# Second layer: the first context, one group's value products and the first pass over the next input move to other slots

## The chip, the cores and the metric

The kernel runs on one core of one Trainium2 chip, as one launch. Its time is the device time in microseconds (us) of one execution; lower is better. A kernel's time is the median of its runs. TensorE (PE), VectorE (DVE), ScalarE (ACT), GpSimd (POOL) and SyncE (SP, which here only issues DMAs) each work through their own list of instructions in order, and wait for one another by semaphores.

## What is computed

The input is 32 batches of 384 tokens with 192 features (after the first stage has taken every second token). There are two layers; each adds an attention and a feed-forward part to the running value `h`. The change concerns only the second layer:

```python
def _L1_attn_ref(x, Wq, bq, Wk, bk, Wv, bv, Wo, bo):
    xq = fake_quant_sym8(x)              # one scale for the whole tensor, round, clip
    Q, K, V = (xq @ Wq + bq), (xq @ Wk + bk), (xq @ Wv + bv)   # 12 heads of 16
    logits = jnp.einsum('bhnd,bhmd->bhnm', Q, K)
    attn = integer_approx_softmax(logits)   # 2**floor(z) * (1 + frac(z)), z less its row maximum
    ctx = jnp.einsum('bhnm,bhmd->bhnd', attn, V)
    return ctx @ Wo + bo
...
h = h + _L1_attn_ref(_layernorm(h, axis=-1), ...)
h = h + _L1_ffn_ref(_layernorm(h, axis=-1), ...)   # 192 -> 768, gelu, 768 -> 192
```

## The kernel before

**Stages.** The first layer takes the first half of the time (until about 1570 us of the span). The second layer then runs as a software pipeline over the 32 batches. One `step(b, ...)` of every engine works on five batches at once: it weighs the values of batch b, forms the scores and row maxima of b + 1, queries and keys of b + 2, the quantised input of b + 3, projection, norm and the first feed-forward product of f = b - 1, and the second feed-forward product of e = b - 2. Steps 0 and 1 are written out, then a loop runs two steps at a time (even and odd use other buffers), and the last steps are written out again.

**Slots.** A step has 36 small units, one for each head and each of the three blocks of 128 queries. They are numbered n = 4 s + k: s counts nine groups from 0 to 8, k the four units of a group. A slot is written (s,k) here. In each slot PE issues two products that run side by side in other rows of the array: `shifted_scores` of batch b (L1933, scores less their maximum, transposed) and `scores` of b + 1 (L1911). ACT turns the first into weights (`weights`, L2122, out tile `big`), DVE takes the row maximum of the second (`maxima`, L2230, out tile `negmax`). Both results sit in two PSUM buffers that alternate, so PE's unit n waits until ACT and DVE are done with unit n - 2. After four units the weights are multiplied with the values (`weigh_values`, L1947, eight short f32 products in the trace). All other work is hung behind the units of certain slots, by `if k == ... and s == ...` in each engine's `step`; this hand-written order is what the change edits.

**What hangs around the change.**

- PE: behind (s,1), s > 0, `weigh_values` of group s - 1, then, by slot, `norm_transposes` (L1963 and L1966, at (5,1)), `ffn_in` 0 to 5 (L348, from (6,1) to (8,3)), `maxima_rows` (L1918). `norm_transposes` waits for DVE's `add_ffn` of the third block (`ho_ready`), for `scale_values` (`v1_ready`) and for `normalise` (`xn4_ready`). `ffn_out` (L1979) and the first `scale_values` product stand at (4,1) and (4,3).
- ACT: at (5,1) `split_high` (L2127, L2129, out tile `ffx`) copies the transposed norm, from (6,1) on `gelu` (L2135).
- DVE: the context of group block j (of three) is `context_inverse` (a transposition out of PSUM, L2239, and a reciprocal, L2241; it waits for three `weigh_values`), `context` (a multiplication, L2245), then POOL's `split_context` (L1824, L1826), then `turn_context` (a transposition, L2252), which `project_out` on PE (L1956) needs. `quantise` (L2202 to L2214) forms the integer input of b + 3: k = 0 normalises `h1` (name `h_even` in the rows) in three instructions, k = 1 and 2 scale, clip and round, k = 3 writes `qnat`, which `quant_transposes` reads in the next step.
- POOL: `maxima_parts` (L1798 to L1810), `add_bias` (L1780), `split` (L1787, L1789), and `statistics` (L1774, L1775), which copies the mean and the inverse deviation that `quantise` 0 uses.
- SP: `load_quant(b + 4)` (L1678) is the last DMA of a step and fills `h1` with the input that `quantise` of the next step reads.

Of the kernel before, what the change touches and what calls it, by code (L numbers as in the profile page):

```python
# [5 lines left out]
ALU = mybir.AluOpType  # L6
# [13 lines left out]
NT = 3  # L20
# [90 lines left out]
def tower(nc, x, w_a, w_b, we_a, we_b, w_down_e, wq_a, wq_b, w_down0, w_out1, w_o, consts, params, out):  # L111
# [16 lines left out]
    with ctx:  # L128
# [1543 lines left out]
        with nc.Block() as block:  # L1672
# [97 lines left out]
            def _(pool):  # L1770
# [57 lines left out]
                def step(b, attn, nxt, n2, n3, f):  # L1828
                    if attn:
                        maxima_parts(b, 1)  # L1830
                    if f is not None:
                        add_bias(f)
                    if n2:
                        split(b + 2, 0)
                    if f is not None:
                        split_context(f, 2)
                    if n2:
                        for i in range(1, 3):
                            split(b + 2, i)
                    if f is not None:  # L1840
                        deviation(f)
                    if attn:
                        split_context(b, 0)
                    if n3:
                        statistics(b + 3)
                    if nxt:
                        maxima_parts(b + 1, 0)
                    if attn:
                        split_context(b, 1)

                nc.gpsimd.partition_all_reduce(allmax[:], absmax[:, 0:1], P, RMAX).then_inc(allmax_ready.sem, 1)
                statistics(0)
# [9 lines left out]
                for i in range(3):  # L1862
                    split(1, i)
                maxima_parts(0, 0)
                step(0, True, True, True, True, None)
                with pool.Fori(1, B - 3) as b:
                    step(b, True, True, True, True, b - 1)
                for b in range(B - 3, B + 1):
                    step(b, b < B, b + 1 < B, b + 2 < B, b + 3 < B, b - 1)

            @block.tensor
            def _(pe):
# [110 lines left out]
                def step(b, par_, first, attn, nxt, n2, f, e):  # L1983
                    q0, q1 = par_, 1 - par_

                    for s in range(NS):
                        for k in range(4):
# [3 lines left out]
                                scores(b + 1, 1 - par_, s, k)  # L1991
                            if k == 1 and s == 0 and f is not None:
                                weigh_values(f, 1 - par_, NS - 1, False)
                            if k == 1 and s > 0 and attn:
                                weigh_values(b, par_, s - 1, first)
                            if k == 1 and s == 0:
                                if e is not None:
# [196 lines left out]
            def _(dve):  # L2194
                def quantise(b, k):

                    if k == 0:
                        dve.wait_ge(qx_landed.sem, qx_landed.nth(b))
                        dve.wait_ge(stat_ready.sem, stat_ready.nth(b))
                        dve.wait_ge(qnat_ready.sem, qnat_ready.before(b))  # L2200
                        for t in range(NT):
                            last = nc.vector.tensor_scalar(qx[:, t, :], h1[:, t, :], mvq[:, t, 0:1], rstdq[:, t:t + 1],  # L2202
                                                           ALU.subtract, ALU.mult)
                        last.then_inc(xq_ready.sem, 1)
                    if k == 1:
                        dve.wait_ge(xq_ready.sem, xq_ready.nth(b, 1))
                        nc.vector.tensor_scalar(qx[:], qx[:], qinv[:], 127.0, ALU.mult, ALU.min).then_inc(xq_ready.sem, 1)
                    if k == 2:
                        dve.wait_ge(xq_ready.sem, xq_ready.nth(b, 2))
                        nc.vector.tensor_scalar(qx[:], qx[:], -128.0, ROUND, ALU.max, ALU.add).then_inc(xq_ready.sem, 1)  # L2210
                    if k == 3:
# [75 lines left out]
                def add_ffn(e, par_, t, q):  # L2287
# [2 lines left out]
                        dve.wait_ge(out_stored.sem, out_stored.before(e))  # L2290
                    nc.vector.tensor_tensor(ho[:, t, :], Q[q][:, 0:D], h4[par_][:, t, :], ALU.add).then_inc(ho_ready.sem, 1)

                def step(b, par_, first, attn, nxt, n3, f, e):
                    q0, q1 = par_, 1 - par_
                    for s in range(NS):
                        for k in range(4):
                            if nxt:
                                maxima(b + 1, s, k)
                            if k == 3 and s == 0 and f is not None:
                                context_inverse(f, 1 - par_, 2, False)  # L2300
                            if k == 1 and s == 1 and f is not None:
                                context(f, 2, False)
                            if k == 3 and s == 1 and e is not None:
                                add_ffn(e, par_, 0, q0)
                            if k == 1 and s == 2 and f is not None:
                                turn_context(f, 2, False)
                            if k == 3 and s == 2 and f is not None:
                                add_attention(f, 1 - par_, 0, q0)
                            if k == 1 and s == 3 and f is not None:
                                add_attention(f, 1 - par_, 1, q1)  # L2310
                                norm_statistics(f, 1 - par_)
                            if k == 3 and s == 3:
                                if attn:
                                    context_inverse(b, par_, 0, first)
                                if e is not None:
                                    add_ffn(e, par_, 1, q0)
                            if k == 1 and s == 4:
                                if attn:
                                    context(b, 0, first)
                                if nxt:  # L2320
                                    scale_values(b + 1, 1 - par_, 0, q1)
                            if k == 3 and s == 4:
                                if attn:
                                    turn_context(b, 0, first)
# [6 lines left out]
                            if k == 3 and s == 5:  # L2331
                                if f is not None:
                                    split_low(f, q0)
                                if n3:
                                    quantise(b + 3, 0)
                            if k == 1 and s == 6 and n3:
                                quantise(b + 3, 1)
# [6 lines left out]
                            if k == 3 and s == 7 and n3:  # L2344
                                quantise(b + 3, 2)
                            if k == 1 and s == 8 and n3:
                                quantise(b + 3, 3)
# [7 lines left out]
                for k in range(4):  # L2355
# [5 lines left out]
                for k in range(3):  # L2361
                    quantise(1, k)
                dve.wait_ge(qT_psum.sem, qT_psum.nth(0))
                quantise(1, 3)
                dve.wait_ge(ones_ready.sem, ones_ready.nth(0))
                scale_values(0, 0, 0, 0)
                scale_values(0, 0, 1, 1)
                for s in range(NS):
                    for k in range(4):
                        maxima(0, s, k)  # L2370
                    if s < 3:
                        quantise(2, s)
                    if s == 3:
                        dve.wait_ge(qT_psum.sem, qT_psum.nth(1))
                        quantise(2, 3)
# [97 lines left out]
```

## Time and profile before

| | |
|---|---|
| median of 3 runs | 2822.33 us (2818.13, 2822.33, 2822.34) |
| profiled execution, its own time | 2818.38 us |
| span of the profiled execution | 2816.6 us |
| PE busy (whole span) | 2417.3 us, 86% |
| DVE busy | 1995.3 us, 71% |
| ACT busy | 1378.2 us, 49% |
| POOL busy | 1374.3 us, 49% |
| two steps of the loop (SP's L1682 starts at 2004.64 and again at 2076.63) | 71.99 us |

The span runs from the first to the last instruction; about 2 us of the execution's own time lie outside it. A row of the timeline gives the start (us from the span's start), the duration, engine, line, operation, out tile and in tiles, and a count when equal instructions follow each other; in brackets stands how long the engine was idle before it and who released it. Ends of matmuls are modelled: products issued one behind the other overlap in the rows, so a group's length is read from its start to the start of what follows. The rows come from one even step, which starts at about 2001 us, and from others that are named.

### The profile page before, as it was taken

The numbers are of one execution on the slowest core, as the hardware profiler recorded it, in microseconds if no ns is written. First come the engines' busy times: TensorE is split into PE (matmuls) and PEld (weight loads), VectorE is DVE, ScalarE is ACT, GpSimd is POOL, SyncE is SP. The second block draws the span as 40 slices with busy tenths as digits, with TensorE's granted clock in tenths as the row PEclk, the third lists the DMA queues.
The fourth block names the chain that finished last, engine by engine and source line by source line (L and its number), as shares of the span: only waits on it lengthen the run. The fifth ranks groups of instructions, "written<-read, shape, count | busy, mean of one in ns | idle before, by whom it ended". The sixth has DMA issues, their size and how long they took to land. (4 is left out here: it accounts for less than half of the span.)

```text
span 2816.6 us, 61887 instructions
## 1 busy us (share of the span) xinstructions
PE 2417.3 (86%) x16840; PEld 1548.0 (55%) x16841; DVE 1995.3 (71%) x5613; ACT 1378.2 (49%) x2800; POOL 1374.3 (49%) x2193
## 2 busy tenths in 40 slices
PE   4699999999999967999900179999999999999998
PEld 3578887878888745777600024444444444444444
DVE  4678888888888732333358478888888888888883
ACT  2333333333433312444323147676666667676664
POOL 1466767777676744666657423333333333333321
PEclk9899999999999988999955579999999999999999
DMA  4354343443334324555468222222222222222210
GB/s 141 96 135 105 96 102 103 100 105 101 105 96 102 92 72 128 136 129 137 120 213 279 90 74 75 76 76 74 73 76 76 74 77 73 77 77 77 76 50 18
DMA packets 389597, 280.49 MB, mean 100 GB/s; under 512 B 205248, under 2 KB 350688, under 8 KB 389408
## 3 DMA queue, kind: packets, MB, share of 16 engines
q1 hardware_dynamic: 363424, 238.63, 32.0%
q0 software_dynamic: 26112, 41.13, 4.5%
q8 instruction: 28, 0.46, 0.1%
q14 instruction: 33, 0.27, 0.0%
HBM read 105.46 MB, written 133.27 MB: 85 GB/s over the span
## 5 line engine op out<-in xcount | busy, mean ns | idle before, releaser
L2122 ACT ACTIVATE big<-ps,cst 128x384 int32<-128x384 f32 x1152 | 602.6, 577 | 220.5 <-PE ps L1933 218.1
L2230 DVE TENSOR_REDUCE negmax<-ps 128x1 f32<-128x384 f32 x1152 | 580.7, 545 | 139.8 <-PE ps L1911 135.4
L348 PE MATMUL ps<-ffx,wa_hi 128*128 128x384 f16 x1152 | 379.1, 330 | 7.5 <-DVE h L1165 5.2
L1947 PE MATMUL ps<-big 128*32 128x384 f32 x2304 | 246.8, 500 | 0.5 <-ACT big L2122 0.4
L938 ACT ACTIVATE silu<-ps 128x384 f32<-128x384 f32 x192 | 94.1, 490 | 264.1 <-PE ps L348 263.8
L810 PE MATMUL ps<-wdown,gu 128*128 128x192 f32 x1152 | 203.7, 328 | 1.8 <-DVE pos_odd L1136 1.1
L1454 DVE TENSOR_TENSOR gu<-ps,stacks 128x512 f32<-128x512 f32 x56 | 58.8, 1049 | 198.7 <-PE ps L1331 198.7
L348 PEld LDWEIGHTS ps<-ffx,wa_hi 128*128 128x128 f16 x1152 | 112.7, 98 | 147.6 <-issue 82.5
L810 PEld LDWEIGHTS ps<-wdown,gu 128*128 128x128 f32 x1152 | 189.8, 191 | 2.4 <-issue 1.2
L348 PE MATMUL ps<-ffx,wb_hi 128*128 128x384 f16 x576 | 188.8, 328 | 0.0
L348 PE MATMUL ps<-ffx,wb_lo 128*128 128x384 f16 x576 | 188.8, 328 | 0.0
L348 PE MATMUL ps<-ffx,wa_lo 128*128 128x384 f16 x576 | 188.8, 328 | 0.0
L1911 PE MATMUL ps<-stacks 48*128 48x384 f16 x576 | 166.6, 343 | 20.7 <-DMA stacks<-parts_scratch 13.3
L1933 PE MATMUL ps<-stacks 64*128 64x384 f16 x576 | 159.3, 331 | 16.8 <-ACT big L2122 11.6
L1798 POOL TENSOR_SCALAR nmf<-negmax 128x24 f32<-128x24 f32 x64 | 17.0, 266 | 320.2 <-DVE negmax L2230 320.2
L1877 PE MATMUL ps<-id,qnat 128*128 128x128 f16 x192 | 17.2, 229 | 181.4 <-DVE qnat L2214 180.8
L1933 PE MATMUL ps<-gu 64*128 64x384 f16 x576 | 157.4, 331 | 14.0 <-ACT big L2122 13.3
L1911 PE MATMUL ps<-gu 48*128 48x384 f16 x576 | 160.5, 332 | 0.3 <-DVE negmax L2230 0.2
L1343 PE MATMUL ps<-wdown_e,gu 128*128 x896 | 156.4, 328 | 2.4 <-issue 2.4
L1343 PEld LDWEIGHTS ps<-wdown_e,gu 128*128 128x128 f32 x896 | 150.2, 192 | 10.6 <-issue 2.7
L1310 POOL DMA_INDIRECT routed_y_scratch<-hid,owner_even x112 | 108.1, 965 | 63.3 <-issue 27.5
L1824 POOL CAST cx<-qd 128x192 f16<-128x192 f32 x96 | 32.9, 343 | 216.3 <-DVE qd L2245 216.3
(356 smaller groups left out, 6277.2 us busy)
## 6 DMA issues: line engine op xcount, KB each, us to landing
big<-routed_y_scratch SPq DMA_DIRECT2D x32, 576.0 KB, 5.0
h_scratch<-h SPq DMA_DIRECT2D x48, 288.0 KB, 4.7
x16a_scratch<-xh SPq DMA_DIRECT2D x32, 288.0 KB, 2.3
h2r<-h_scratch SPq DMA_DIRECT2D x32, 288.0 KB, 4.8
base_scratch<-h SPq DMA_DIRECT2D x32, 288.0 KB
big<-base_scratch SPq DMA_DIRECT2D x32, 288.0 KB, 3.0
h_even<-h_scratch SPq DMA_DIRECT2D x32, 288.0 KB, 2.7
parts_scratch<-decay SPq DMA_DIRECT2D x96, 96.0 KB, 1.8
```

The lines of the kernel that those rows point to most:

```text
L348: last = nc.tensor.matmul(out_, w, a, start=i == 0, stop=i == len(terms) - 1)
L810: last = nc.tensor.matmul(D3[:, t, 0:D], gu[:, j, cols(t)], wdown0[:, j, :], start=j == 0, stop=j == HS0 - 1)
L938: nc.scalar.activation(silu[:, i % 2, :], G[i % 2][:, 0:N], ACT.Silu).then_inc(silu_ready.sem, 1)
L1310: nc.gpsimd.indirect_dma_start(yt_dram[:, :], to, y_tile[p][:, c, :], None).then_inc(y_sent[p].sem, 16)
L1343: last = nc.tensor.matmul(Y4[:, t, 0:D], h_tile[p][j][:, cols(t)], wdown_e[:, bass.ds(e + j, 1), :], start=j == 0, stop=j == 1)
L1454: nc.vector.tensor_tensor(fourth(h_tile[p][0]), by_token(UT[p]), by_token(s_tile[p][0]), ALU.mult).then_inc(hid1_ready.sem, 1)
L1824: nc.gpsimd.tensor_copy(cx16[:, :, 0:DH], c32).then_inc(cx_split.sem, 1)
L1911: nc.tensor.matmul(S[n % 2], st_[r, h // 2, cols(s % NT)], st_[r, NG + h // 2, :], start=True, stop=True).then_inc(s_psum.sem, 1)
L1933: nc.tensor.matmul(T[n % 2], st_[r, NG + h // 2, cols(s % NT)], st_[r, h // 2, :], start=True, stop=True).then_inc(sT_psum.sem, 1)
L1947: last = nc.tensor.matmul(ct[k * 32:k * 32 + 32], v1[par_][m][:, at:at + 2 * DH], pT[(4 * s + k) % 12].bitcast(F32), start=m == 0, stop=m ...
L2122: nc.scalar.activation(pT[n % 12], T[n % 2], ACT.Relu, scale=LOG2E * BITS, bias=cst[:, K_QSC:K_QSC + 1]).then_inc(p_ready.sem, 1)
L2230: nc.vector.tensor_reduce(negmax[:, s % NT, h % 2, h // 2:h // 2 + 1], S[n % 2], AX.X, ALU.max, negate=True).then_inc(max_ready.sem, 1)
```

## The change

- DVE: `context_inverse(b, 0)` moves from (3,3) to (5,1), `context(b, 0)` from (4,1) to (6,1), `turn_context(b, 0)` from (4,3) to (6,3). Those of block 1 move from (6,3), (7,1), (7,3) to (7,1), (7,3), (8,3).
- DVE: the three instructions of `quantise` 0, which stood together behind (5,3), become three steps of one instruction each at (0,1), (1,1), (1,3). The three passes behind them move from (6,1), (7,3), (8,1) to (6,1), (7,1), (8,1). All six places are in one table, `QUANT`.
- PE: `weigh_values` of group 4 moves from (5,1) to (5,3), so it stands behind `norm_transposes` and two more pairs.
- POOL: `statistics` is done for b + 4 at the end of the step instead of for b + 3 in its middle, and `split_context(b, 0)` stands behind `maxima_parts(b + 1, 0)`. The loop is one step shorter, one more step is written out.
- DVE, before the first step: the input of batch 2 is quantised in six steps instead of four; 40 semaphore increments instead of 32 stand ahead of the second layer's code (`fill`).

No instruction of arithmetic is added or dropped.

```diff
@@ gpsimd @@
-                    if attn:
-                        split_context(b, 0)
-                    if n3:
-                        statistics(b + 3)
                     if nxt:
                         maxima_parts(b + 1, 0)
                     if attn:
+                        split_context(b, 0)
                         split_context(b, 1)
+                    if n4:
+                        statistics(b + 4)
...
+                statistics(3)
                 step(0, True, True, True, True, None)
-                with pool.Fori(1, B - 3) as b:
+                with pool.Fori(1, B - 4) as b:
@@ tensor @@
-                            if k == 1 and s > 0 and attn:
+                            if s > 0 and k == (3 if s == 5 else 1) and attn:
                                 weigh_values(b, par_, s - 1, first)
@@ vector: quantise @@
-                        for t in range(NT):
-                            last = nc.vector.tensor_scalar(qx[:, t, :], h1[:, t, :], mvq[:, t, 0:1], rstdq[:, t:t + 1],
-                                                           ALU.subtract, ALU.mult)
-                        last.then_inc(xq_ready.sem, 1)
-                    if k == 1:
+                    if k < NT:
+                        last = nc.vector.tensor_scalar(qx[:, k, :], h1[:, k, :], mvq[:, k, 0:1], rstdq[:, k:k + 1],
+                                                       ALU.subtract, ALU.mult)
+                        if k == NT - 1:
+                            last.then_inc(xq_ready.sem, 1)
+                    if k == 3:
...
@@ vector: step @@
+                QUANT = [(0, 1), (1, 1), (1, 3), (6, 1), (7, 1), (8, 1)]
...
+                            if n3 and s < 2 and (s, k) in QUANT:
+                                quantise(b + 3, QUANT.index((s, k)))
...
-                            if k == 3 and s == 3:
-                                if attn:
-                                    context_inverse(b, par_, 0, first)
...
+                            if k == 1 and s == 5 and attn:
+                                context_inverse(b, par_, 0, first)
+                            if k == 3 and s == 5 and f is not None:
+                                split_low(f, q0)
+                            if k == 1 and s == 6 and attn:
+                                context(b, 0, first)
                             if k == 3 and s == 6 and attn:
+                                turn_context(b, 0, first)
+                            if k == 1 and s == 7 and attn:
                                 context_inverse(b, par_, 1, first)
-                            if k == 1 and s == 7 and attn:
+                            if k == 3 and s == 7 and attn:
                                 context(b, 1, first)
-                            if k == 3 and s == 7 and attn:
+                            if k == 3 and s == 8 and attn:
                                 turn_context(b, 1, first)
...
-                fill(dve, 32)
+                fill(dve, 40)
```

**The order on DVE from (4,3) to (6,3).** The names are those of the list above; `negmax` is a row maximum, `qd` and `sinv` are `context_inverse` and `context`, `xsT_a` is `turn_context(b, 0)`, `ffx` is `split_low`, `xn<-h_even` the first pass over the next input. Before, in step 1:

```order
L2252 STREAM_TRANSPOSE xsT_a<-cx 128x384
L2276 TENSOR_SCALAR xn<-h,mv,rstd 128x192 x3
L2220 SCALAR_TENSOR_TENSOR big<-ps,qscale,par 128x12x16
L2230 TENSOR_REDUCE negmax<-ps 128x1 x4
L2282 TENSOR_TENSOR ffx<-ps,ffx 128x384
L2284 TENSOR_TENSOR ffx<-ps,ffx 64x384
L2202 TENSOR_SCALAR xn<-h_even,mvq,rstdq 128x192 x3
L2230 TENSOR_REDUCE negmax<-ps 128x1 x2
L2207 TENSOR_SCALAR xn<-xn,qinv 128x576
L2230 TENSOR_REDUCE negmax<-ps 128x1 x2
L2239 STREAM_TRANSPOSE qd<-ps 128x384
L2241 RECIPROCAL sinv<-qd 128x12
```

And now, the same stretch of step 1:

```order
L2277 TENSOR_SCALAR xn<-h,mv,rstd 128x192 x3
L2221 SCALAR_TENSOR_TENSOR big<-ps,qscale,par 128x12x16
L2231 TENSOR_REDUCE negmax<-ps 128x1 x2
L2240 STREAM_TRANSPOSE qd<-ps 128x384
L2242 RECIPROCAL sinv<-qd 128x12
L2231 TENSOR_REDUCE negmax<-ps 128x1 x2
L2283 TENSOR_TENSOR ffx<-ps,ffx 128x384
L2285 TENSOR_TENSOR ffx<-ps,ffx 64x384
L2231 TENSOR_REDUCE negmax<-ps 128x1 x2
L2246 TENSOR_TENSOR qd<-qd,sinv 128x12x16
L2208 TENSOR_SCALAR xn<-xn,qinv 128x576
L2231 TENSOR_REDUCE negmax<-ps 128x1 x2
```

The transposition and the reciprocal of the first context now stand between the maxima of (5,1) and (5,2), the three instructions of the first pass are gone from behind `split_low`, and no transposition stands ahead of the norm any more.

**The order on PE in slots (5,1) to (6,0) of step 1.** `L1947` is `weigh_values` of group 4, `L1963` and `L1966` are `norm_transposes`:

```order
@@ -1432,5 +1432,4 @@
 L1933 MATMUL ps<-gu 128x384
 L1911 MATMUL ps<-stacks 128x384
-L1947 MATMUL ps<-big 32x384 x4
 L1963 MATMUL ps<-cst,xn 128x128 x3
 L1966 MATMUL ps<-cst,xn 64x128 x3
@@ -1439,4 +1438,5 @@
 L1933 MATMUL ps<-gu 128x384
 L1911 MATMUL ps<-stacks 128x384
+L1947 MATMUL ps<-big 32x384 x4
 L1933 MATMUL ps<-gu 128x384
 L1911 MATMUL ps<-stacks 128x384
```

The products of the values now stand behind the transpositions and the pairs of (5,2) and (5,3).

## Rows read from the trace of the kernel before

**Rows 1.** Windows: one even step (length, busy us of each engine, granted clock, DMA)
```profile
2002.41:2038.40 35.99, 34.57 (x268) 17.12 (x264) 29.76 (x75) 25.14 (x51) 11.64 (x27) 1.00 0.28 75
```
**Rows 2.** Timeline of PE in that step, slots (5,1) to (6,3)
```profile
2022.52 0.85 PE L1947 MATMUL ps<-big 128*32 128x384 f32 x8
2023.30 0.55 PE L1963 MATMUL ps<-cst,xn 128*128 128x128 f32 x3
...
2025.26 0.33 PE L1933 MATMUL ps<-stacks 64*128 64x384 f16 x1 [0.66 <-ACT big L2122]
...
2026.07 0.85 PE L1947 MATMUL ps<-big 128*32 128x384 f32 x8
...
2027.78 0.33 PE L1933 MATMUL ps<-stacks 64*128 64x384 f16 x1
...
2028.82 0.34 PE L348 MATMUL ps<-ffx,wa_hi 128*128 128x384 f16 x1
```
**Rows 3.** Timeline of ACT in the same step
```profile
2022.54 1.05 ACT L2122 ACTIVATE big<-ps,cst 128x384 int32<-128x384 f32 x2 [1.95 <-PE ps L1933]
2023.88 0.49 ACT L2127 ACTIVATE ffx<-ps 128x384 f16<-128x384 f32 x1 [0.30 <-PE ps L1963]
...
2024.64 2.12 ACT L2122 ACTIVATE big<-ps,cst 128x384 int32<-128x384 f32 x4
```
**Rows 4.** Timeline of DVE in the same step
```profile
2021.14 0.56 DVE L2252 STREAM_TRANSPOSE xsT_a<-cx 128x384 f16<-128x384 f16 x1
...
2022.73 0.40 DVE L2220 SCALAR_TENSOR_TENSOR big<-ps,qscale,par 128x192 f32<-128x192 f32 x1
...
2024.51 1.02 DVE L2230 TENSOR_REDUCE negmax<-ps 128x1 f32<-128x384 f32 x2 [0.45 <-PE ps L1911]
2025.45 0.55 DVE L2282 TENSOR_TENSOR ffx<-ps,ffx 128x384 f16<-128x384 f32 x1
...
2026.61 0.96 DVE L2202 TENSOR_SCALAR xn<-h_even,mvq,rstdq 128x192 f32<-128x192 f32 x3
2027.49 1.01 DVE L2230 TENSOR_REDUCE negmax<-ps 128x1 f32<-128x384 f32 x2
...
2029.78 0.57 DVE L2239 STREAM_TRANSPOSE qd<-ps 128x384 f32<-128x384 f32 x1
2030.38 0.23 DVE L2241 RECIPROCAL sinv<-qd 128x12 f32<-128x12 f32 x1
```
**Rows 5.** Waits of PE, 1700 to 2700 us (waited for: us in total, times, longest)
```profile
PE ps L1933 <- ACT big L2122: 19.6, 28, 0.7
```
**Rows 6.** Timeline of PE in step 29, slots (6,2) and (6,3)
```profile
2711.52 0.33 PE L1933 MATMUL ps<-gu 64*128 64x384 f16 x1
...
2711.96 0.34 PE L348 MATMUL ps<-ffx,wa_hi 128*128 128x384 f16 x1
```
**Rows 7.** Timeline of DVE, slots (0,2), (1,2), end of (1,3)
```profile
2003.43 1.02 DVE L2230 TENSOR_REDUCE negmax<-ps 128x1 f32<-128x384 f32 x2 [0.87 <-PE ps L1911]
...
2007.12 1.02 DVE L2230 TENSOR_REDUCE negmax<-ps 128x1 f32<-128x384 f32 x2 [0.71 <-PE ps L1911]
2009.90 0.36 DVE L2291 TENSOR_TENSOR ho<-ps,h 128x192 f32<-128x192 f32 x1 [1.76 <-PE ps L1979]
```
**Rows 8.** Timeline of DVE in step 31
```profile
2756.41 0.98 DVE L2245 TENSOR_TENSOR qd<-qd,sinv 128x192 f32<-128x192 f32 x1
```
**Rows 9.** Timeline of POOL: start of the even step, and step 31
```profile
2003.04 1.42 POOL L1780 TENSOR_TENSOR h<-h,par 128x576 f32<-128x576 f32 x1
...
2755.77 1.41 POOL L1780 TENSOR_TENSOR h<-h,par 128x576 f32<-128x576 f32 x1
```
**Rows 10.** Timeline of SP's queue in the even step, and landing of its DMA
```profile
2033.05 0.37 SPq L1678 DMA_DIRECT2D h_even<-h_scratch  x1
...
DMA to landing us min/median/max: 2.6/2.6/2.9
```
**Rows 11.** Timeline of POOL ahead of the first step
```profile
1598.60 0.90 POOL L1789 TENSOR_TENSOR decay<-silu,decay 128x384 f16<-128x384 f32 x1 [7.23 <-issue]
```

More of the change, by code:

```diff
@@ L1826, in split_context, with step @@
                     nc.gpsimd.tensor_tensor(cx16[:, :, DH:2 * DH], c32, cx16[:, :, 0:DH], ALU.subtract).then_inc(cx_split.sem, 1)
-                def step(b, attn, nxt, n2, n3, f):
+                def step(b, attn, nxt, n2, n4, f):
                     if attn:
@@ L1864, in _ @@
                 maxima_parts(0, 0)
+                statistics(3)
                 step(0, True, True, True, True, None)
-                with pool.Fori(1, B - 3) as b:
+                with pool.Fori(1, B - 4) as b:
                     step(b, True, True, True, True, b - 1)
-                for b in range(B - 3, B + 1):
-                    step(b, b < B, b + 1 < B, b + 2 < B, b + 3 < B, b - 1)
+                for b in range(B - 4, B + 1):
+                    step(b, b < B, b + 1 < B, b + 2 < B, b + 4 < B, b - 1)
             @block.tensor
@@ L2200, in quantise @@
                         dve.wait_ge(qnat_ready.sem, qnat_ready.before(b))
-                        for t in range(NT):
-                            last = nc.vector.tensor_scalar(qx[:, t, :], h1[:, t, :], mvq[:, t, 0:1], rstdq[:, t:t + 1],
-                                                           ALU.subtract, ALU.mult)
-                        last.then_inc(xq_ready.sem, 1)
-                    if k == 1:
+                    if k < NT:
[4 more added lines that the diff above has]
+                    if k == 3:
                         dve.wait_ge(xq_ready.sem, xq_ready.nth(b, 1))
                         nc.vector.tensor_scalar(qx[:], qx[:], qinv[:], 127.0, ALU.mult, ALU.min).then_inc(xq_ready.sem, 1)
-                    if k == 2:
+                    if k == 4:
                         dve.wait_ge(xq_ready.sem, xq_ready.nth(b, 2))
                         nc.vector.tensor_scalar(qx[:], qx[:], -128.0, ROUND, ALU.max, ALU.add).then_inc(xq_ready.sem, 1)
-                    if k == 3:
+                    if k == 5:
                         dve.wait_ge(xq_ready.sem, xq_ready.nth(b, 3))
@@ L2311, in step @@
                                 norm_statistics(f, 1 - par_)
-                            if k == 3 and s == 3:
-                                if attn:
-                                    context_inverse(b, par_, 0, first)
[L2315 to L2321, printed above, removed]
+                            if k == 3 and s == 3 and e is not None:
+                                add_ffn(e, par_, 1, q0)
+                            if k == 1 and s == 4 and nxt:
+                                scale_values(b + 1, 1 - par_, 0, q1)
                             if k == 3 and s == 4:
-                                if attn:
-                                    turn_context(b, 0, first)
                                 if f is not None:
@@ L2330, in step @@
                                     scale_values(b + 1, 1 - par_, 1, q1)
[L2331 to L2337, printed above, removed]
+                            if k == 1 and s == 5 and attn:
[4 more added lines that the diff above has]
+                                context(b, 0, first)
                             if k == 3 and s == 6 and attn:
+                                turn_context(b, 0, first)
+                            if k == 1 and s == 7 and attn:
                                 context_inverse(b, par_, 1, first)
-                            if k == 1 and s == 7 and attn:
+                            if k == 3 and s == 7 and attn:
                                 context(b, 1, first)
-                            if k == 3 and s == 7 and attn:
+                            if k == 3 and s == 8 and attn:
                                 turn_context(b, 1, first)
[L2344 to L2347, printed above, removed]
-                fill(dve, 32)
+                            if n3 and s > 5 and (s, k) in QUANT:
+                                quantise(b + 3, QUANT.index((s, k)))
+                fill(dve, 40)
                 dve.wait_ge(allmax_ready.sem, allmax_ready.nth(0))
@@ L2354, in _ @@
                 dve.wait_ge(qscale_ready.sem, qscale_ready.nth(0))
-                for k in range(4):
+                for k in range(6):
                     quantise(0, k)
@@ L2360, in _ @@
                                             cst[:, K_MAXROW:K_MAXROW + 1], None, ALU.add).then_inc(maxrow_ready.sem, 1)
-                for k in range(3):
+                for k in range(5):
                     quantise(1, k)
                 dve.wait_ge(qT_psum.sem, qT_psum.nth(0))
-                quantise(1, 3)
+                quantise(1, 5)
                 dve.wait_ge(ones_ready.sem, ones_ready.nth(0))
@@ L2370, in _ @@
                         maxima(0, s, k)
-                    if s < 3:
+                    if s < 5:
                         quantise(2, s)
-                    if s == 3:
+                    if s == 5:
                         dve.wait_ge(qT_psum.sem, qT_psum.nth(1))
-                        quantise(2, 3)
+                        quantise(2, 5)
                 step(0, 0, True, True, True, True, None, None)
```

## The prediction

> **What bounds the kernel now.** I read the window of one step first: PE is busy for 34.57 of 35.99 us at a granted clock of 1.00, DVE for 29.76, ACT for 25.14, POOL for 11.64 [rows 1]. So PE sets the pace of the second layer, and what counts is where PE stands still. Its share hides this, because the modelled ends of matmuls run over short stalls. I therefore read PE's timeline by starts. Two pairs with nothing to wait for take 0.43 us: in step 29 the pairs of (6,2) and (6,3) start at 2711.52 and what follows at 2711.96, 0.44 us [rows 6]. Against that measure the step has two large holes.
>
> *Hole D, at (6,0) and (6,1).* The eight products at 2022.52 take 0.78 us, then the norm is transposed from 2023.30 [rows 2], ACT copies it (two copies from 2023.88 to 2024.64) and only then makes the weights of (5,2) and (5,3) [rows 3]. PE has only the pairs of (5,2) and (5,3) to do meanwhile. The pair of (6,0) starts at 2025.26 after 0.66 us of idle that ACT ended, (6,1) waits again, and the next products start at 2026.07. The transpositions and two slots end at about 2024.54, so (6,0) and (6,1) cost 1.53 us instead of 0.43: 1.10 us are lost. ACT ends this idle in each of the 28 steps between 1700 and 2700 us [rows 5].
>
> *Hole E, at (6,2) and (6,3).* They start at 2027.78 and the next block at 2028.82 [rows 2], 1.04 us instead of 0.44: 0.60 us are lost. The cause is DVE. Behind the maxima of (5,3) it does `split_low` and then the first pass, 0.96 us at 2026.61, so the maxima of (6,0) and (6,1) begin at 2027.49 [rows 4] and PE's units two further on wait for them. Step 29 has the same order but no quantising (b + 3 is past the last batch), and there the hole is gone [rows 6].
>
> **The change part by part.**
>
> *First pass.* It leaves the place behind `split_low` and costs 0.37 us in each of three places where DVE was idle: 0.87 us ahead of (0,2), 0.71 ahead of (1,2), 1.76 ahead of `add_ffn` [rows 7]. Nobody waits there; 0.34 to 1.4 us of idle are left. In place of the pass, `context` (0.35) and the scaling (0.5) follow the maxima of (6,1), but PE then has products and `ffn_in` in front of it (1.71 us from 2026.07 to 2027.78 [rows 2]). E is worth 0.60 us a step; bounds 0.3 (DVE still a little late, from the first context that now stands at (5,1)) and 0.60.
>
> *First context.* Its transposition and reciprocal cost DVE about 0.75 us wherever they stand (0.57 from 2029.78, 0.23 from 2030.38 [rows 4]). At (5,1) they come before the maxima of (5,2). `turn_context` leaves (4,3), where it took DVE from 2021.14 to about 2021.63; the scaling of the values that starts at 2022.73 then ends at 2022.64 instead of 2023.13 [rows 4]. The norm's transpositions wait for that scaling.
>
> *Values' products of group 4.* They leave the front of the transpositions. The transpositions could begin at 2022.52; held by DVE (2022.64 and 0.17 more, the distance from 2023.13 to 2023.30 [rows 2, 4]) they begin at 2022.81. They are over at 2023.62, the two slots at 2024.05, the moved products at 2024.84. ACT: weights from 2022.54, the copies behind them at the earliest at 2023.50 (0.96 later), weights of (5,2) and (5,3) 0.76 after that at 2024.26, the second done at 2025.31 [rows 3]. PE's (6,1) can follow at 2025.37, its next products 0.34 later at 2025.71, not 2026.07. DVE gives the same: maxima of (5,0) and (5,1) until about 2023.6, context until 2024.3, maxima of (5,2) and (5,3) until 2025.3, and (6,1) needs the latter. So D is worth 0.36 us, with up to 0.09 more since DVE also frees PE's (4,3) earlier; I take 0.40. Above, all 1.10 would go if both ACT and DVE were early; below, 0 if the context delays DVE by another 0.4.
>
> *The rest, at nothing.* The second context moves one half-group later and ends at (8,3); `project_out` needs only the third, so nobody waits. POOL does `split_context(b, 0)` behind the maxima's parts, some 1.1 us of work against four slots until `turn_context`. `statistics` is needed at (0,1) of the next step, about 3 us after POOL is done. The load of `h1` is issued at 2033.05 and lands 2.6 us later [rows 10]; before it was wanted at (5,3) of the next step, now at (0,1), about 2038.6: 2.9 us to spare. This cover is the one to watch.
>
> *Sum.* 0.40 + 0.60 = 1.00 us in 28 steps (1 to 28) is 28.0 us; steps 29 and 30 have D alone, 0.8; steps 0 and 31 and the start I leave at nothing. That is 28.8 us from the profiled execution's own 2818.4: 2789.6. That execution lies at the low end of the runs, whose median is 3.9 us higher (2822.3 gives 2793.5). I predict 2792.
>
> **A rule weighed.** A multiplication on DVE with both inputs in SBUF, 0.35 us elsewhere, took 0.98 us at 2756.41 [rows 8], while POOL's `add_bias` ran from 2755.77 to 2757.18 [rows 9]: it ended 0.21 us after it. So DVE can be held until POOL's instruction ends. The Trainium skill ("SBUF — State Buffer", section on the two separate sides) says that the two engines share a port pair as an exclusive lock, held for a whole instruction, and that two SBUF inputs or the fast two-port forms, `tensor_scalar` among them, take it. By that rule the trace agrees, and the passes moved to (0,1), (1,1) and (1,3), where POOL is busy, may be held; the sum would then lose what the next paragraph's first rival gives.
>
> **Rivals.**
>
> *The first pass is held by POOL.* In the rows before, the piece at (0,1) would run from 2002.5 to 2002.9, `add_bias` begins at 2003.04 [rows 7, 9]; so it just comes first. If it came second, it would end at 2004.67 (0.21 after `add_bias`), the maxima of (0,2) would begin 1.2 us late and PE's (1,0) and (1,1) some 0.65 us late. Left: 0.35 us a step, 10 us, 2812.
>
> *Only one hole closes.* If the context at (5,1) makes DVE the late one at (6,0) and (6,1), D gives nothing: 17 us, 2805. For it: my margin of DVE against ACT there is zero. Against: DVE loses 0.5 us of work before it.
>
> *More than forecast.* If the transpositions begin at 2022.5 and DVE keeps up, D gives 0.7 or more: 2784 and below, to 2775.
>
> *Slower: fetching code at the loop's return.* DVE's loop and POOL's stand elsewhere among the instructions (8 more increments ahead of DVE's). POOL once stood idle for 7.23 us with nothing to wait for but its own instructions [rows 11]. If the shifted loop of DVE did this at each of its 13 returns, with about 1 us covered, it would cost 80 us: 2822 + 80 - 29 = 2873. It decides from 2.2 us a return. Against: in the loop before, the longest idle of DVE is the 1.76 us that PE explains [rows 7]. The Trainium skill ("Runtime: NRT & Kernel Launch", section on instruction fetch) says that a taken branch to code outside the two-page window stalls for a fetch. No row here shows one at a loop's return.
>
> *Slower: the input comes late.* If `h1` landed 5 us later than in rows 10, DVE would stand at (0,1) and the gain be gone. Nothing speaks for it.
>
> *Nothing.* PE loses the same time at the next wait of ACT, at (8,1) or (0,1): those waits hang on `gelu` behind PE's own products and move with PE, so I don't expect it.
>
> **How the numbers follow.** The forecast (2784 to 2799) has 0.61, more gain 0.09, part of it (one hole or POOL's hold, 2799 to 2813) 0.19, no change 0.04, slower 0.07 (code 0.04, input and the rest 0.03). The range leaves out the slower cases, no change and the last of the large gains: 2777 to 2812. A change under 0.2% (5.6 us) can't be told from none here. Faster 0.89, same 0.04, slower 0.07.
>
> **What would show it.** Right: step length 35.0 us; the transpositions (L1963) start 0.2 to 0.3 us after the maxima's pair of (5,1) is through, with `scale_values` as releaser; from the copies of ACT no idle of PE longer than 0.4 us; (6,2) and (6,3) take 0.44 us; DVE's idle ahead of (0,2) shrinks to about 0.5. Wrong: first-pass instructions of DVE longer than 0.4 us; an idle of DVE ahead of them ended by a DMA or POOL; idle of DVE or POOL by issue at each second step; a new wait at (5,2) or (7,0).

## The result

| | before | changed |
|---|---|---|
| median of the runs | 2822.33 us (3 runs) | 2793.03 us (3 runs, 2789.20 to 2793.05) |
| profiled execution, its own time | 2818.38 us | 2793.05 us |
| two steps of the loop (start to start of SP's residual load) | 71.99 us | 69.82 us |

The ratio is 0.9896, with a 95% interval of 0.9883 to 0.9909: the change makes the kernel 1.0% faster. A second session, with the same two kernels against each other, gave 0.9894 (0.9878 to 0.9909). The forecast was 2792 us, within 2777 to 2812.

The two profiled executions are not to be subtracted as they stand. The one of before is the fastest of its three, the changed one the slowest, and the second layer starts 4 us later in it: the scale `qscale` is formed at 1574.12 us before and at 1578.08 us after, in code that the change does not touch; among kernels with the changed one's code up to there it came between 1572.83 us (feed-forward product first, below) and 1581.05 (the changed kernel in the second session). From there to the end of the span before took 2816.6 - 1574.1 = 1242.5 us, after 2791.2 - 1578.1 = 1213.1 us: 29.4 us less, as the medians say (29.3).

**The stretch with the two holes, after.** First the timeline of TensorE in an odd step of the changed kernel, slots (5,0) to (6,3) (start, duration, engine, line, operation; in brackets the idle before it and who ended it). It answers to [rows 2].

```profile
1983.54 0.33 PE L1933 MATMUL ps<-gu 64*128 64x384 f16 x1
...
1984.22 0.54 PE L1963 MATMUL ps<-cst,xn 128*128 128x128 f32 x3 [0.17 <-DVE big L2221]
...
1985.45 0.85 PE L1947 MATMUL ps<-big 128*32 128x384 f32 x8
1986.39 0.32 PE L1933 MATMUL ps<-gu 64*128 64x384 f16 x1
...
1987.11 0.85 PE L1947 MATMUL ps<-big 128*32 128x384 f32 x8
...
1988.82 0.33 PE L1933 MATMUL ps<-gu 64*128 64x384 f16 x1
...
1989.25 0.34 PE L348 MATMUL ps<-ffx,wa_hi 128*128 128x384 f16 x1
```

Hole E is gone: (6,2) and (6,3) take 1989.25 - 1988.82 = 0.43 us. Hole D is smaller and lies in two pieces. The pair of (5,1) is through at 1983.98 (0.43 us for two slots), the transpositions start at 1984.22, 0.24 us later, released by VectorE's scaling. From the end of the products (1985.45 and 0.79) to the next products at 1987.11 there are 0.87 us for a pair that needs 0.43, so 0.44 us. Together that is 0.68 us instead of 1.10. No row names a releaser at (6,0) and (6,1); taken one by one, ScalarE's weights of (5,3) end at 1986.72 and VectorE's maximum of (5,3) at 1986.66, and (6,1) starts at 1986.77.

A third place gives a little: slots (4,0) and (4,1), up to `ffn_out`. Before, where the first context's transposition stood at (3,3), and after:

```profile
2019.17 0.33 PE L1933 MATMUL ps<-stacks 64*128 64x384 f16 x1
...
2019.69 1.24 PE L1979 MATMUL ps<-wout,hid 128*128 128x192 f32 x6
```

```profile
1980.72 0.33 PE L1933 MATMUL ps<-gu 64*128 64x384 f16 x1
...
1981.15 1.24 PE L1979 MATMUL ps<-wout,hid 128*128 128x192 f32 x6
```

The two slots take 0.43 us instead of 0.52 (0.43 instead of 0.50 in the other step of the loop).

The window of one step, against [rows 1] (length, busy us of PE, weight loads, VectorE, ScalarE, GpSimd, then granted clock, DMA share and rate):

```profile
1966.38:2001.17 34.79, 34.04 (x267) 16.99 (x266) 30.97 (x75) 24.95 (x51) 11.88 (x27) 1.00 0.28 78
```

This is the shorter of the loop's two steps (34.79 and 35.03 us); before they took 35.89 and 36.10, so the mean step is 1.09 us shorter. VectorE is busy 1.0 us longer a step over the two steps together (61.99 instead of 59.98), with the same number of instructions. Of that 0.9 us are the three instructions of the first pass; the next rows say why.

**VectorE's first pass, after.** Timeline of VectorE in the same step: the three single instructions and the idle times that they went into, which were [rows 7].

```profile
1964.32 0.37 DVE L2202 TENSOR_SCALAR xn<-h_even,mvq,rstdq 128x192 f32<-128x192 f32 x1
1965.17 1.02 DVE L2231 TENSOR_REDUCE negmax<-ps 128x1 f32<-128x384 f32 x2 [0.47 <-PE ps L1911]
...
1968.07 0.97 DVE L2202 TENSOR_SCALAR xn<-h_even,mvq,rstdq 128x192 f32<-128x192 f32 x1
1968.96 1.01 DVE L2231 TENSOR_REDUCE negmax<-ps 128x1 f32<-128x384 f32 x2
1969.89 0.53 DVE L2202 TENSOR_SCALAR xn<-h_even,mvq,rstdq 128x192 f32<-128x192 f32 x1
1971.48 0.36 DVE L2292 TENSOR_TENSOR ho<-ps,xs 128x192 f32<-128x192 f32 x1 [1.06 <-PE ps L1979]
```

And GpSimd in the same stretch:

```profile
1964.78 1.41 POOL L1780 TENSOR_TENSOR h<-h,par 128x576 f32<-128x576 f32 x1
...
1968.01 0.91 POOL L1789 TENSOR_TENSOR decay<-silu,decay 128x384 f16<-128x384 f32 x1
1968.87 0.37 POOL L1824 CAST cx<-qd 128x192 f16<-128x192 f32 x1
...
1969.81 0.50 POOL L1787 CAST qk_min<-silu 128x384 f16<-128x384 f32 x1
```

At (0,1) the instruction comes before `add_bias` (1964.78) and takes 0.37 us. At (1,1) it stands beside a subtraction of GpSimd that runs until 1968.92, and takes 0.97 us; at (1,3) a cast holds it, 0.53 us. The 0.71 us of idle ahead of (1,2) are used up, and about 1.1 us are left ahead of `add_ffn`. TensorE does not wait for it.

### The profile page after: what moved, and what is told of

It reads as the page before. It is cut to its first block and busy times, and to the rows that moved or that the text cites. A ratio compares the mean times of both kernels' runs of the same rounds, so it can differ in the third digit from the quotient of the medians.

```text
span 2791.2 us, 61867 instructions
## 1 busy us (share of the span) xinstructions
PE 2404.5 (86%) x16840; PEld 1548.5 (55%) x16841; DVE 2024.8 (73%) x5613; ACT 1371.2 (49%) x2800; POOL 1378.7 (49%) x2193
## 5 line engine op out<-in xcount | busy, mean ns | idle before, releaser
L1947 PE MATMUL ps<-big 128*32 128x384 f32 x2304 | 248.0, 502 | 0.4 <-ACT big L2122 0.4
L1157 DVE TENSOR_TENSOR gu<-ps,silu 128x384 f32<-128x384 f32 x192 | 106.3, 554 | 41.9 <-ACT silu L938 26.2
```

Of the source, the lines that this page charges most:

```text
L1157: nc.vector.tensor_tensor(gu[:, i, :], U[i % 2][:, 0:N], silu[:, i % 2, :], ALU.mult).then_inc(hid_ready.sem, 1)
L1947: last = nc.tensor.matmul(ct[k * 32:k * 32 + 32], v1[par_][m][:, at:at + 2 * DH], pT[(4 * s + k) % 12].bitcast(F32), start=m == 0, stop=m ...
```

## Experiments

The change has three parts that can be put back one by one: the products of group 4 (P), the first pass (Q) and the contexts (C). With all three it is the changed kernel. `Products alone` is the kernel before with P. The other partial kernels are built from the changed one, so they keep what goes with it: `statistics` at the end of the step, the shorter loop of GpSimd, the 40 increments, the longer start and the later passes of `quantise` at (7,1) and (8,1). `Contexts alone` has all of that besides C and gains 0.08 us a step, so these side edits neither cost nor give much. Each kernel below ran 4 or more times (the changed one 3 times) beside the kernel before. The table gives its ratio and the length of two steps of the loop from its profile, halved; the gain is against 36.00 us of before.

| kernel | parts | ratio (95%) | us per step | gain per step |
|---|---|---|---|---|
| products alone | P | 1.0001 (0.9992, 1.0010) | 35.92 | 0.08 |
| contexts alone | C | 0.9997 (0.9988, 1.0006) | 35.92 | 0.08 |
| first pass alone | Q | 0.9930 (0.9917, 0.9944) | 35.40 | 0.60 |
| pass back | P, C | 0.9958 (0.9945, 0.9972) | 35.60 | 0.40 |
| contexts back | P, Q | 0.9943 (0.9928, 0.9957) | 35.33 | 0.67 |
| products back | Q, C | 0.9929 (0.9915, 0.9943) | 35.33 | 0.67 |
| changed | P, Q, C | 0.9896 (0.9883, 0.9909) | 34.91 | 1.09 |

**Products back.** In the changed kernel:

```diff
-                            if s > 0 and k == (3 if s == 5 else 1) and attn:
+                            if k == 1 and s > 0 and attn:
                                 weigh_values(b, par_, s - 1, first)
```

> The changed kernel with the values' products of group 4 back at (5,1), ahead of the norm's transpositions; contexts and first pass stay at their new slots. My theory: hole D is back whole (about 1.1 us at (6,0) and (6,1), the next products some 0.4 us later in the step than in the changed kernel), hole E stays closed; some 11 us slower than the changed kernel, 17 to 19 us faster than the kernel before. Rival (the products' place does not matter, the earlier scaling of the values does): within 3 us of the changed kernel.

Measured: 2804.33 us, 11 us slower than the changed kernel. TensorE's timeline has hole D whole again:

```profile
1985.74 0.85 PE L1947 MATMUL ps<-big 128*32 128x384 f32 x8
1986.53 0.55 PE L1963 MATMUL ps<-cst,xn 128*128 128x128 f32 x3
...
1988.58 0.32 PE L1933 MATMUL ps<-gu 64*128 64x384 f16 x1 [0.75 <-ACT big L2122]
...
1989.30 0.85 PE L1947 MATMUL ps<-big 128*32 128x384 f32 x8
```

The transpositions start when the products are through, and from 1985.74 to 1989.30 there are 3.56 us; in [rows 2] it is 3.55 (2022.52 to 2026.07). In the changed kernel the stretch with the same work, 1983.98 to 1987.11, has 3.13 us. The early scaling is of no use while TensorE comes late.

**Contexts back.** All six context slots of before, and GpSimd's `split_context(b, 0)` ahead of `maxima_parts(b + 1, 0)`; without that VectorE and GpSimd would wait for each other.

> The changed kernel with both contexts at the slots of before (and GpSimd's split of the first one ahead of the maxima's parts again), products and first pass at the new slots. My theory: the scaling of the values ends 0.5 us later, so the transpositions cannot start before the place they had before, and moving the products brings nothing: D costs as before, E stays closed; 11 us slower than the changed kernel, 17 to 19 us faster than before. Rival (moving the products alone closes part of D): within 4 us of the changed kernel. Second rival (the context at (5,1) is itself a cost on VectorE): faster than the changed kernel.

Measured: 2805.34 us, 12 us slower than the changed kernel. VectorE's transposition is back ahead of the norm, and TensorE stands at its transpositions. First TensorE, then VectorE:

```profile
1986.28 0.54 PE L1964 MATMUL ps<-cst,xn 128*128 128x128 f32 x3 [0.68 <-DVE big L2222]
```

```profile
1984.15 0.57 DVE L2254 STREAM_TRANSPOSE xsT_a<-cx 128x384 f16<-128x384 f16 x1
1984.64 0.92 DVE L2278 TENSOR_SCALAR xn<-h,mv,rstd 128x192 f32<-128x192 f32 x3
...
1985.74 0.41 DVE L2222 SCALAR_TENSOR_TENSOR big<-ps,qscale,par 128x192 f32<-128x192 f32 x1
```

**Products alone** (the kernel before with P) and **contexts alone** (the changed kernel with products and first pass back) complete this.

> The kernel before with one edit: the values' products of group 4 at (5,3) instead of (5,1). My theory: the transpositions still start where they did, since the scaling of the values holds them there, so PE only stands idle first and has the products later; ScalarE's chain and both holes keep their sums: within 3 us of before. Rival (the products' place alone closes D): 10 to 13 us faster.

> The kernel before with only the contexts at the new slots; first pass at (5,3), products at (5,1). My theory: the scaling ends earlier but PE is not at the transpositions earlier, and E is as wide: between 0 and 4 us faster (0.09 us a step at (4,3)). Rival (moving the context itself is worth a good part of the 29 us): 8 us or more faster.

Measured: 2821.35 and 2820.79 us beside 2820.14 of before. In the first, TensorE waits 0.67 us for VectorE before the transpositions; in the second, 0.74 us for ScalarE at (6,0). The 0.08 us of contexts alone lie at (4,0) and (4,1), where the two slots take 0.43 us here too (1982.78 to 1983.21). So two parts that are worth 0.08 us a step each are worth 0.40 together: the transpositions have two latest predecessors, TensorE's products and VectorE's scaling, and both had to move. Neither median shows the 0.08 us; it would be 2 us of 2820.

**Pass back and pass alone.** `QUANT` gets its first three slots at (5,3); and the changed kernel with the two edits above undone.

> The changed kernel with the three instructions of the first pass back behind split_low at (5,3), all else as changed. My theory: hole E is back, now 0.7 us since context and scaling stand behind it on VectorE too; 17 to 20 us slower than the changed kernel, 9 to 12 us faster than before. Rival (VectorE has enough air at (6,1) since the context's transposition left (6,3)): under 5 us slower than the changed kernel.

> The kernel before with only the first pass split over (0,1), (1,1), (1,3) (with GpSimd's statistics one batch earlier); contexts and products at the slots of before. My theory: E closes alone, 0.60 us in some 29 steps: 16 to 19 us faster than before. Rival (the holes hide one another): under 10 us faster.

Measured: 2811.16 us, 18 us slower than the changed kernel; 2802.22 us, 18 us faster than before. Hole E with the pass back, TensorE and then VectorE:

```profile
1993.48 0.33 PE L1933 MATMUL ps<-gu 64*128 64x384 f16 x1
...
1994.61 0.34 PE L348 MATMUL ps<-ffx,wa_hi 128*128 128x384 f16 x1
```

```profile
1992.39 0.96 DVE L2202 TENSOR_SCALAR xn<-h_even,mvq,rstdq 128x192 f32<-128x192 f32 x3
1993.27 1.02 DVE L2231 TENSOR_REDUCE negmax<-ps 128x1 f32<-128x384 f32 x2
```

The two slots take 1.13 us, so the hole is 0.70 us here and 0.60 before. Once D is smaller TensorE comes to (6,2) earlier, and the pass is as long as ever. So products and contexts give 0.42 (D) and 0.09 at (4,0), less the 0.10 by which E grows: the 0.40 of the table. With the pass moved too the 0.10 is not lost, and this is why the three parts together give 1.09 us and not 0.40 + 0.60.

**Pieces later.** The second and third instruction at (2,3), where GpSimd is idle, and at (3,3), where it has only `deviation` on 128x3.

```diff
-                QUANT = [(0, 1), (1, 1), (1, 3), (6, 1), (7, 1), (8, 1)]
+                QUANT = [(0, 1), (2, 3), (3, 3), (6, 1), (7, 1), (8, 1)]
```

> The changed kernel with the second and third instruction of the first pass at (2,3) and (3,3), where GpSimd is idle, instead of (1,1) and (1,3). If GpSimd's instructions hold them at (1,1) and (1,3) (0.97 and 0.53 us there in the trace of the changed kernel, 0.37 at (0,1)), they take 0.37 us each at the new places. Time: my theory says that what they wait is in idle of VectorE, so within 3 us of the changed kernel; at (3,3) they stand ahead of add_ffn and the scaling, which could cost 0.1 us a step (3 us). Rival (the held instructions cost TensorE time): 5 to 10 us faster than the changed kernel.

Measured: 2792.40 us, no difference. On VectorE the pieces are short; the last row is GpSimd's, beside the third piece:

```profile
1963.66 0.37 DVE L2202 TENSOR_SCALAR xn<-h_even,mvq,rstdq 128x192 f32<-128x192 f32 x1
1973.46 0.36 DVE L2202 TENSOR_SCALAR xn<-h_even,mvq,rstdq 128x192 f32<-128x192 f32 x1
1978.27 0.37 DVE L2202 TENSOR_SCALAR xn<-h_even,mvq,rstdq 128x192 f32<-128x192 f32 x1
```

```profile
1977.96 0.88 POOL L1818 TENSOR_TENSOR rstd<-var,neghalf 128x3 f32<-128x3 f32 x1
```

So GpSimd's instructions do hold VectorE's at (1,1) and (1,3), by 0.6 and 0.16 us, and here this costs nothing. Not every one does: the third piece ran beside `deviation` and kept its 0.37 us.

**The same idea at the next transposition.** TensorE also stands 0.5 us at (0,3), while ScalarE copies the transposed input (`L1885` waits for `qT`, in the kernels above alike). The products of group 8 of the batch before stand ahead of those transpositions. In the changed kernel, one edit:

```diff
-                            if k == 1 and s == 0 and f is not None:
+                            if k == 3 and s == 0 and f is not None:
                                 weigh_values(f, 1 - par_, NS - 1, False)
```

> The changed kernel with one more edit of the same kind: the values' products of group 8 of the batch before move from (0,1) to (0,3), so that they stand behind quant_transposes and two pairs, and before queries_keys. In the changed kernel PE stands 0.54 us at (0,3) while ScalarE copies the transposed input. My theory (work that waits for nothing fills the idle behind a transposition): that idle goes, 0.45 to 0.55 us in 30 steps, 13 to 16 us faster than the changed kernel, 2777 to 2780. Rival (VectorE's context_inverse of the third block, which waits for these products at (0,3), becomes late and holds the maxima of (1,0)): under 5 us, or slower.

Measured: 2781.86 us (ratio to before 0.9861, 0.9845 to 0.9877), 11 us faster than the changed kernel, short of the expected 13 to 16. The profile has 0.28 us a step instead of 0.5, which is 8 us in 28 steps; the medians are of different sessions. The wait for `qT` is gone, and another has come. TensorE:

```profile
1958.42 0.51 PE L1877 MATMUL ps<-id,qnat 128*128 128x128 f16 x6
1959.02 0.33 PE L1933 MATMUL ps<-gu 64*128 64x384 f16 x1
...
1959.49 0.33 PE L1933 MATMUL ps<-gu 64*128 64x384 f16 x1
...
1959.83 0.85 PE L1947 MATMUL ps<-big 128*32 128x384 f32 x8
```

The pair takes 0.81 us instead of 0.43: (0,2) and (0,3) wait for the weights of (0,0) and (0,1), which ScalarE used to do while the products ran.

**Feed-forward product first.** One edit in the changed kernel: `weigh_values` of groups 6 and 7 goes behind `ffn_in` at (7,1) and (8,1), so that `gelu` starts earlier.

> The changed kernel with one more edit: at (7,1) and (8,1) TensorE does ffn_in (2 and 4) first and the values' products of groups 6 and 7 behind it, instead of the other way round. In the changed kernel (8,1) and (0,0) to (0,1) of the next step cost 0.67 us instead of 0.43, since ScalarE's gelu of the product just before stands ahead of the weights. My theory: gelu starts 0.8 us earlier, both idles go: 0.24 us twice in 30 steps, 12 to 15 us faster than the changed kernel. Rival (ffn_in now comes before gelu has freed its buffer, or ScalarE is late anyway): under 5 us, or slower.

Measured: 2781.00 us (0.9859, 0.9843 to 0.9876), 0.29 us a step. A part of the expected 0.48 is lost: the slots ahead of `ffn_in` at (7,1) take 0.61 us instead of 0.43 (1947.76 to 1948.37), while ScalarE's `gelu` of the product before runs until 1948.3. That fits the rival's mechanism, at a smaller size; no row names the releaser. The slots (1,0) and (1,1) still take 0.70 us (1958.21 to 1958.91).

> The changed kernel with the edits of the two runs before together: products of group 8 at (0,3), and ffn_in ahead of the products at (7,1) and (8,1). My theory: the gains add and a little more, since the pair of (0,2) and (0,3), which waits for the weights of (0,0) and (0,1) once nothing stands between, is helped by an earlier ScalarE: 24 to 30 us faster than the changed kernel, 2763 to 2769. Rival (both draw on the same wait of ScalarE around (0,0)): no more than the better of the two.

Measured: 2779.72 us (0.9857, 0.9840 to 0.9874); 0.43 us a step against 0.28 and 0.29 of the single edits. The rival was nearer: with both edits TensorE waits 29 times between 1700 and 2700 us for ScalarE's weights, 7.3 us in all, at (0,2).

**Between the pairs.** With `ffn_in` first, the products of group 8 go behind (0,2), between the two pairs (`k == 2` in the edit above).

> The changed kernel with ffn_in ahead of the products at (7,1) and (8,1), and the values' products of group 8 behind slot (0,2), between the pairs of (0,2) and (0,3). With these products behind (0,3), the pair of (0,2) and (0,3) took 0.81 us instead of 0.43, since ScalarE had not done the weights of (0,0) and (0,1), and the idle behind the transpositions was only moved. My theory: between the pairs the products fill that wait too; 0.3 us a step less than with them at (0,3), 18 to 24 us faster than the changed kernel, 2769 to 2775. Rival (the copy of the transposed input on ScalarE, behind which queries_keys stands, now sets the pace): no better than 2778.

> The changed kernel itself, once more beside the kernel above, so that the two stand against the same runs of before: 2790 to 2794 us.

Measured in one session: 2777.72 us (ratio to before 0.9840, 0.9827 to 0.9854) and 2793.15 us (0.9894). This version beats both kernels, by 1.6% and 0.5%. A step takes 34.35 us in its profile (34.50 and 34.21 in turn), 0.55 less than in the changed kernel, and around the products TensorE has:

```profile
1958.57 0.51 PE L1877 MATMUL ps<-id,qnat 128*128 128x128 f16 x6
1959.31 0.33 PE L1933 MATMUL ps<-gu 64*128 64x384 f16 x1 [0.23 <-ACT big L2126]
...
1959.65 0.85 PE L1947 MATMUL ps<-big 128*32 128x384 f32 x8
1960.44 0.33 PE L1933 MATMUL ps<-gu 64*128 64x384 f16 x1
...
1960.71 0.34 PE L1885 MATMUL ps<-qT,qa_hi 128*128 128x384 f16 x1
```

The wait for `qT` of the changed kernel is gone, and (1,0) and (1,1) take 0.49 us (1961.30 to 1961.79) instead of 0.69. One is left, 0.23 us at (0,2), for the weights of (0,0). The 0.55 us in 28 steps are 15.4 us, which is what the medians differ by. So the expectation failed in its size: putting the products between the pairs brought 0.12 us a step (34.47 to 34.35) and not 0.3, and the median is 3 us above the expected range, where the rival had put it (no better than 2778). The rival's cause, the copy of the transposed input, isn't what TensorE waits for in this trace; it is the weights.

## Why the prediction was right

- *What bounds the kernel.* TensorE's stalls, read from starts and not from busy shares. Confirmed: the gain per step, 1.09, is what the two holes lost, 0.42 and 0.60, and what (4,0) and (4,1) lost, 0.07 to 0.09.
- *D, taken at 0.40 us.* The transpositions start 0.24 us after TensorE is ready (0.29 forecast), and the pair at (6,0) and (6,1) loses 0.44 us. The working gave 0.36, and up to 0.09 more for (4,3); the trace has 0.42 and 0.09, and the 0.09 lies at (4,0) and (4,1). The releaser of the transpositions is the one named, the scaling. At (6,1) ScalarE is 0.06 us later than VectorE, as named, but a row with it as releaser is missing. The rival that only one hole closes was 0.06 us away: the working had no margin of VectorE, and there is hardly any.
- *That D needs both moves* was only implied in the working (start of the transpositions as the later of two times). Products alone, contexts alone and the two together show it: 0.08, 0.08, 0.40.
- *E, taken at 0.60.* Right alone (0.60). Beside a shortened D the pass costs 0.70, so its removal is worth 0.69 there, but 0.10 of that only takes back what the shorter D had lost to it. The miss of the sum, 0.09 us a step, lies in the first term: D and (4,0) together are worth 0.5 us and were taken at 0.40.
- *Steps 29, 30 and 31.* Forecast 0.8 us; they took 0.48, 0.20 and 0.67 us less, 1.4 in all.
- *Start, taken at nothing.* Steps 0 and 1 became longer by 0.9 and 0.2 us (32.77 and 35.14 against 31.87 and 34.93). The granted clock in them was 0.81 and 0.90, in the execution before 0.88 and 0.95, and in the second session steps 0 and 1 of the same changed kernel took 32.0 us at 0.82 and 37.1 us at 0.87. So this varies between executions; whether the change has a part in it stays open. The sum: 29.4 (27 steps of 1.09, steps 2 to 28) + 1.4 - 1.1, and less what lies ahead of step 0 (0.25 us longer), gives the 29.4 us. The forecast of 28.8 had 28 steps, with step 1, which gained nothing. It came so near by luck, because small misses cancel: 2.4 us too little for steps 2 to 28 and 0.6 for the last three, 2.1 too much for steps 0 and 1, and 0.25 ahead of them.
- *Rival of GpSimd's hold.* The hold is real but fell at (1,1) and (1,3) and not at (0,1), where the order was as I read it (the instruction ends at 1964.69, `add_bias` starts at 1964.78; a margin of 0.1 us, thinner than the 0.2 of the rows). At (1,1) it ate the whole idle and cost nothing. The rule weighed in the prediction had named all three places; the rival priced only (0,1). Among the signs of being wrong stood a first-pass instruction longer than 0.4 us. It was seen (0.97 and 0.53 us), and the forecast held all the same: that sign was too strict, since what counts is whether anybody waits behind it.
- *Rival of no gain.* TensorE's next waits did not grow: (0,0) and (0,1) take 0.67 us before (2037.23 to 2037.90) and 0.68 after (1962.86 to 1963.54), and the wait for `qT` at (0,3) is 13.2 us in 28 times between 1700 and 2700 us in both kernels.
- *Rivals on code and input.* Not seen. The load of `h1` is issued at 1993.47 and lands 2.9 us later; it is wanted at 1999.04, 2.7 us on. Between 1700 and 2700 us neither VectorE nor GpSimd is idle by issue.

## What to carry to other kernels

When an engine waits for a copy that follows its own transposition, put work that waits for nothing behind the transposition and not ahead of it, and look for what else holds the transposition: two predecessors that end together are worth next to nothing one by one (here 0.08 us each, 0.40 together). Measure such holes from start to start of the instructions around them; busy shares don't show them. After each hole is closed look for the next wait of the same engine, since a filler was often also the cover of something else, as the products of group 8 were for the weights of (0,0).

## What the runs showed of the hardware

The first-pass instruction of VectorE (128x192, float32, SBUF to SBUF) took 0.97 us beside a GpSimd subtraction of 0.91 us and 0.53 us beside a cast of 0.50 us, and ended 0.12 and 0.11 us after them. With its place moved to idle GpSimd ((2,3) in pieces later) it took 0.36. Small instructions of GpSimd held nothing: it kept its 0.37 us at (0,1), beside two on 128x12, and at (3,3) of pieces later, beside `deviation` on 128x3. VectorE's maxima, which read PSUM, kept their mean of 0.54 to 0.55 us in both kernels.

In the kernel before, three of these instructions took 10.38 us, the first of them 9.80 (until 1584.37), while GpSimd cleared two large tiles and six small ones:

```profile
1574.57 10.38 DVE L2202 TENSOR_SCALAR xn<-h_even,mvq,rstdq 128x192 f32<-128x192 f32 x3
```

```profile
1574.23 4.00 POOL L1854 MEMSET stacks<- 128x4608 f16 x1
1578.11 4.00 POOL L1854 MEMSET gu<- 128x4608 f16 x1
1581.98 2.28 POOL L1857 MEMSET big<- 128x384 f32 x6
```

The Trainium skill ("SBUF — State Buffer", section on the two separate sides) says that the two engines share a port pair as an exclusive lock, which the instruction that starts first holds for its whole length. Beside the subtraction and the cast the traces agree: the later instruction ended just after the earlier one. The other rows don't follow from this alone. VectorE's instruction did not get through when the first clear ended at 1578.23, but only after the whole row of clears, and the small instructions did not hold it. Why is open.
